# Counting rounds in pairs, and another order of the opening, in a graph attention layer

**Profile.** How to read it: one execution, slowest core, us unless ns; L and a number is a source line. 1 busy time by engine, 2 the same in 40 slices (tenths; PEclk the granted TensorE clock), 3 DMA queues, 4 the chain that set the end, 5 groups by cost and what they waited for, 6 DMA issues and landing times. The chain is left out here.

```text
span 1102.2 us, 16387 instructions
## 1 busy us (share of the span) xinstructions
PE 1069.4 (97%) x5563; PEld 872.7 (79%) x5563; DVE 520.5 (47%) x974; ACT 325.2 (30%) x534; POOL 45.2 (4%) x119
## 2 busy tenths in 40 slices
PE   6799999989999999999999999999999999999996
PEld 4587877767888888888888888888888888888885
DVE  5687867524033444422344444134444422455667
ACT  5334354421322222242222223322222232222322
POOL 1200000000000000000000000000000000140000
PEclk9899999989999999999999999999999999999999
DMA  8395453210011111000111110101111100311121
GB/s 317 109 280 189 161 193 118 76 55 4 36 62 62 46 46 46 26 22 38 61 46 46 46 46 23 38 23 61 46 46 46 46 0 0 116 46 46 47 84 56
DMA packets 30698, 78.80 MB, mean 71 GB/s; under 512 B 3215, under 2 KB 13705, under 8 KB 27334
## 3 DMA queue, kind: packets, MB, share of 16 engines
q1 hardware_dynamic: 28966, 68.46, 19.0%
q0 software_dynamic: 1696, 9.90, 2.5%
HBM read 60.97 MB, written 17.38 MB: 71 GB/s over the span
## 5 line engine op out<-in xcount | busy, mean ns | idle before, releaser
L69 PE MATMUL sps<-hT_hi,qt_hi 128*128 128x512 f32 (+1 forms) x480 | 178.4, 372 | 0.0
L71 PE MATMUL sps<-hT_hi,qt_lo 128*128 128x512 f32 (+1 forms) x480 | 169.9, 354 | 0.0
L70 PE MATMUL sps<-hT_lo,qt_hi 128*128 128x512 f32 (+1 forms) x480 | 169.1, 352 | 0.0
L69 PE MATMUL wps<-g_hi,pt_hi 128*128 128x512 f32 (+1 forms) x400 | 157.0, 393 | 0.0
L70 PE MATMUL wps<-g_lo,pt_hi 128*128 128x512 f32 (+1 forms) x400 | 156.0, 390 | 0.0
L71 PE MATMUL wps<-g_hi,pt_lo 128*128 128x512 f32 (+1 forms) x400 | 155.9, 390 | 0.0
L1095 DVE TENSOR_TENSOR pt_lo<-tps,pt_hi 128x512 fp32r<-128x512 f32 (+1 forms) x120 | 66.5, 557 | 166.4 <-ACT pt_hi L980 89.4
L980 ACT CAST pt_hi<-tps 128x512 fp32r<-128x512 f32 (+1 forms) x120 | 57.3, 481 | 265.9 <-PE tps L836 265.9
L71 PEld LDWEIGHTS sps<-hT_hi,qt_lo 128*128 128x128 f32 x480 | 90.8, 189 | 13.5
L70 PEld LDWEIGHTS sps<-hT_lo,qt_hi 128*128 128x128 f32 x480 | 91.2, 190 | 10.8
L69 PEld LDWEIGHTS sps<-hT_hi,qt_hi 128*128 128x128 f32 x480 | 90.9, 189 | 10.5
(11 more groups left out here) (221 smaller groups left out, 1575.4 us busy)
## 6 DMA issues: line engine op xcount, KB each, us to landing
logs_in<-log_counts SPq DMA_DIRECT2D x40, 625.0 KB, 3.9
log_counts<-log_round SPq DMA_DIRECT2D x40, 157.0 KB, 3.1
raw<-in_Wv SPq DMA_DIRECT2D x4, 1024.0 KB, 5.0
raw<-in_Ws SPq DMA_DIRECT2D x4, 1024.0 KB, 6.2
M_all<-m_out SPq DMA_DIRECT2D x16, 256.0 KB, 3.2
A_all<-o_a SPq DMA_DIRECT2D x16, 256.0 KB, 3.2
a_raw<-A_all POOLq DMA_DIRECT2D x4, 1024.0 KB, 5.1
raw<-in_Wl SPq DMA_DIRECT2D x3, 1024.0 KB, 8.4
```

The lines of the kernel that those rows point to most:

```text
L69: nc.tensor.matmul(out, l_hi, r_hi, start=start, stop=False, skip_group_check=True)
L70: nc.tensor.matmul(out, l_hi, r_lo, start=False, stop=False, skip_group_check=True)
L71: return nc.tensor.matmul(out, l_lo, r_hi, start=False, stop=stop, skip_group_check=True)
```

**Starting point.**

| what | value |
| --- | --- |
| time, median of 3 runs | 1104.38 us (1103.98 to 1105.28) |
| profiled execution: its time, its span | 1103.92 us, 1102.2 us |
| busy share of the span: PE, DVE, ACT, POOL | 97%, 47%, 30%, 4% |
| DVE busy in 60 to 80, 80 to 100, 100 to 120 us | 16.96, 13.73, 16.75 of 20 us |
| mean of a 512-column matmul, L69 into `sps` | 0.372 us |
| PE's first matmul; `fold_and_count`'s last one starts | 6.92 us; 229.37 us |

**Reference program.**

```python
h = jnp.maximum(_layernorm(x, axis=-1), 0.0)
q = (h @ Wq + bq).reshape(n, H, 512)
k = (h @ Wk + bk).reshape(n, H, 512)
v = (h @ Wv + bv).reshape(n, H, 512)
alpha = jnp.einsum('ehc,ehc->eh', q[dst], k[src]) / np.sqrt(512)
ex = jnp.exp(alpha - jax.ops.segment_max(alpha, dst, num_segments=n)[dst])
attn = ex / jax.ops.segment_sum(ex, dst, num_segments=n)[dst]
agg = jax.ops.segment_sum(attn[:, :, None] * v[src], dst, num_segments=n).reshape(n, H * 512)
x_attn = agg + h @ Wskip + bskip
y = x_attn @ Wlin + blin + x_attn[:, :512]
out = x + gamma * (y - mean(y)) / sqrt(var(y) + 1e-05) + beta
```

**Modification.** The first loads go out on two queues, in two parts each. 14 matmuls on zeros run before the first product. The bias rows are prepared before the scalar constants ("picks"), which go behind the first round's one-hots, and the conversion of the edges goes behind the split of Wlin. GpSimd writes the first eight windows' keys before its all-reduce. `HEAD_START` is 62 instead of 42, "turn" and "dots" come later in a head, rounds are counted two in a row with both rounds' items behind them, and a round's bank is opened with 2 columns instead of 314. In `attend` TensorE no longer waits for its own products to tell GpSimd that a buffer is read; GpSimd waits for the products itself.

```diff
+WARM = 14
...
-        items += [(("uw", h, 0), 16)] + ([(("dots", 0, 0), 1)] if h == 0 else [])
-        items += [(("A", h, 0), 12), (("turn", h, 0), 2)]
-        items += [(("A", h, m), 12) for m in range(1, KT)] + [(("vs", h, 0), 8), (("B", h, 0), 12)]
+        items += [(("uw", h, 0), 16)] + [(("A", h, m), 12) for m in range(KT)]
+        items += [(("vs", h, 0), 8), (("turn", h, 0), 2)] + ([(("dots", 0, 0), 1)] if h == 1 else [])
+        items += [(("B", h, 0), 12)]
...
-HEAD_START, TAIL = 42, 12
+HEAD_START, TAIL = 62, 12
...
-            for c in range(KT):
-                for n in range(2):
-                    m, h = LOADS[n]
-                    sp.dma_start(raw[n][:, c, :], io[NAMES[m]][h][:, c, :]).then_inc(first_in[n][c], 16)
...
+            sp.dma_start(raw[0][:, 0, :], io[NAMES[m]][h][:, 0, :]).then_inc(first_in[0][0], 16)
+            sp.dma_start(dst_i[:, :], io["dst"]).then_inc(dst_in, 16)
+            sp.dma_start(raw[0][:, 1:KT, :], io[NAMES[m]][h][:, 1:KT, :]).then_inc(first_in[0][1], 16)
...
+            for w in range(WIN_SLOTS):
+                iota(win_iota[:, w, :], [[1, P]], w * P).then_inc(win_keys, 1)
             pool.wait_ge(vals_done, 1)
             nc.gpsimd.partition_all_reduce(...).then_inc(rng_done, 1)
-            for w in range(NW):
-                if w >= WIN_SLOTS:
-                    pool.wait_ge(win_done, (w - WIN_SLOTS) // KW + 1)
+            for w in range(WIN_SLOTS, NW):
+                pool.wait_ge(win_done, (w - WIN_SLOTS) // KW + 1)
                 iota(win_iota[:, w % WIN_SLOTS, :], [[1, P]], w * P).then_inc(win_keys, 1)
...
+            for c in range(1, KT):
+                first_lo_of(c)
+            prepare_biases()
             add_eye()
             split_lo(2)
-            prepare_biases()
...
             split_lo(3)
+            dve.wait_ge(src_in, 16)
+            nc.vector.tensor_copy(dstf[:, :], dst_i[:, :])
...
                 if r == 0:
                     split_lo(4)
+                    prepare_picks()
...
+            pe.wait_ge(zero_done, 1)
+            for _ in range(WARM):
+                nc.tensor.matmul(wbank[0][:, 0:KW * SB], zero16[:, 0:P], zero16[:, :], start=True, stop=True)
...
-                if c == 1:
+                if c == 0:
                     pe.wait_ge(consts, 1)
                     pe.wait_ge(dw_done, 1)
...
-                nc.tensor.matmul(bank[:, 0:KW * SB], zero16[:, 0:P], zero16[:, :], start=True, stop=False,
+                nc.tensor.matmul(bank[:, 0:2], zero16[:, 0:P], zero16[:, 0:2], start=True, stop=False,
                                  skip_group_check=True)
...
-                for item in WORK[r + 1]:
+            for r in range(0, ROUNDS, 2):
+                count_round(r)
+                count_round(r + 1)
+                for item in WORK[r + 1] + WORK[r + 2]:
                     work(item)
...
-                    pool.wait_ge(m_used, h)
+                    pool.wait_ge(w_done[1], use(h - 1, 11) + 1)
...
-                pool.wait_ge(a_used, h + 1)
+                pool.wait_ge(w_done[1], use(h - 1, 21) + 1 if h else START)
...
-                pe.wait_ge(w_done[1], use(h, 11) + 1)
-                pe.sem_inc(m_used, 1)
...
-                pe.wait_ge(w_done[1], use(h, 21) + 1)
-                pe.sem_inc(a_used, 1)
```

More of the change, by code:

```diff
@@ L46 @@
 assert all((n * BLK_MUL) >> BLK_SHIFT == n // SB for n in range(N)) and N * BLK_MUL < 1 << 24
-CONSTS = 9
+CONSTS = 8
+WARM = 14
 SCALE = float(D) ** -0.5
@@ L209, in fold_and_count @@
         raw_in = [sem(f"raw_in{j}") for j in range(RAWS)]
-        first_in = [[sem(f"first_in{j}{c}") for c in range(KT)] for j in range(2)]
-        pad_done, consts, tiny_done = sem("pad_done"), sem("consts"), sem("tiny_done")
+        first_in = [[sem(f"first_in{j}{c}") for c in range(2)] for j in range(2)]
+        pad_done, consts, tiny_done, zero_done = sem("pad_done"), sem("consts"), sem("tiny_done"), sem("zero_done")
         step_d, dw_done, gt_done, vals_done, rng_done = (sem("dve_step"), sem("dw_done"), sem("gt_done"),
@@ L217, in fold_and_count @@
                                                                sem("w_lo_done"), sem("eye_added"))
-        bias_ready = sem("bias_ready")
+        bias_ready, picks_ready = sem("bias_ready"), sem("picks_ready")
         m0_done, m0_taken = sem("m0_done"), sem("m0_taken")
@@ L259, in store_logs @@
                 sp.dma_start(rows, logs[r % LOG_SLOTS][:, :, :]).then_inc(logs_stored[r % LOG_SLOTS], 16)
-            for c in range(KT):
-                for n in range(2):
-                    m, h = LOADS[n]
-                    sp.dma_start(raw[n][:, c, :], io[NAMES[m]][h][:, c, :]).then_inc(first_in[n][c], 16)
-                if c == 0:
-                    sp.dma_start(dst_i[:, :], io["dst"]).then_inc(dst_in, 16)
-                    sp.dma_start(src_i[:, :], io["src"]).then_inc(src_in, 16)
+            m, h = LOADS[0]
+            sp.dma_start(raw[0][:, 0, :], io[NAMES[m]][h][:, 0, :]).then_inc(first_in[0][0], 16)
+            sp.dma_start(dst_i[:, :], io["dst"]).then_inc(dst_in, 16)
+            sp.dma_start(raw[0][:, 1:KT, :], io[NAMES[m]][h][:, 1:KT, :]).then_inc(first_in[0][1], 16)
             load(2)
@@ L271, in _ @@
             load(3)
+            sp.dma_start(src_i[:, :], io["src"]).then_inc(src_in, 16)
             load(4)
@@ L313, in iota @@
                                       allow_small_or_imprecise_dtypes=True)
+            nc.gpsimd.memset(zero16[:, :], 0.0).then_inc(zero_done, 1)
             nc.gpsimd.memset(xs[:, NT - 1, :], 0.0).then_inc(pad_done, 1)
@@ L327, in _ @@
             iota(iota_col[:, :], [[1, SBP]]).then_inc(consts, 1)
-            nc.gpsimd.memset(zero16[:, :], 0.0).then_inc(consts, 1)
             nc.gpsimd.memset(tiny[:, :], NONE).then_inc(tiny_done, 1)
+            for w in range(WIN_SLOTS):
+                iota(win_iota[:, w, :], [[1, P]], w * P).then_inc(win_keys, 1)
             pool.wait_ge(vals_done, 1)
@@ L381, in take @@
                 last.then_inc(prod_free, 1)
+            m, h = LOADS[1]
+            act.dma_start(raw[1][:, 0, :], io[NAMES[m]][h][:, 0, :]).then_inc(first_in[1][0], 16)
+            act.dma_start(raw[1][:, 1:KT, :], io[NAMES[m]][h][:, 1:KT, :]).then_inc(first_in[1][1], 16)
             for c in range(KT):
                 for n in range(2):
-                    act.wait_ge(first_in[n][c], 16)
+                    act.wait_ge(first_in[n][min(c, 1)], 16)
                     nc.scalar.copy(w_hi[n][:, c, :], raw[n][:, c, :]).then_inc(first_hi, 1)
@@ L450, in prepare_biases @@
                 dve.wait_ge(bias_in, 64)
-                dve.wait_ge(consts, 4)
+                dve.wait_ge(consts, 2)
                 for n, (group, at) in enumerate(((0, 0), (1, 2), (2, 0), (2, 2))):
@@ L454, in prepare_biases, with prepare_picks @@
                     step(nc.vector.tensor_copy(hi, bias[:, n, :]))
-                    nc.vector.tensor_tensor(lo, bias[:, n, :], hi.bitcast(F32), ALU.subtract)
+                    last = nc.vector.tensor_tensor(lo, bias[:, n, :], hi.bitcast(F32), ALU.subtract)
+                last.then_inc(bias_ready, 1)
+            def prepare_picks():
+                dve.wait_ge(consts, 4)
                 step(nc.vector.tensor_scalar(quarter[:, :], row_number[:, :], 32.0, None, ALU.is_ge))
@@ L468, in prepare_biases @@
                 nc.vector.tensor_reduce(bkq4[:, :], bkq[:, :].rearrange("p (h c) -> p h c", h=H), AX_X,
-                                        ALU.add).then_inc(bias_ready, 1)
+                                        ALU.add).then_inc(picks_ready, 1)
             first_lo_of(0)
@@ L509, in _ @@
             split_lo(3)
+            dve.wait_ge(src_in, 16)
+            nc.vector.tensor_copy(dstf[:, :], dst_i[:, :])
+            step(nc.vector.tensor_copy(srcf[:, :], src_i[:, :]))
+            step(nc.vector.tensor_scalar(blk_i[:, :], srcf[:, :], float(BLK_MUL), None, ALU.mult))
+            step(nc.vector.tensor_scalar(blk_i[:, :], blk_i[:, :], BLK_SHIFT, None, ALU.arith_shift_right))
+            step(nc.vector.tensor_copy(blk[:, :], blk_i[:, :]))
             for k in range(2):
@@ L649, in work @@
                 elif kind == "dots":
+                    pe.wait_ge(picks_ready, 1)
                     last = nc.tensor.matmul(out[:, 0:H], ones[:, :], bkq4[:, :], start=True, stop=True)
@@ L683, in _, with count_round @@
                 pe.reg_mov(turn, 1)
-            for r in range(ROUNDS):
+            def count_round(r):
                 bank = wbank[r % 2]
@@ L744, in attend @@
         m_in, a_in, logs_in, row_in, x_in = sem("m_in"), sem("a_in"), sem("logs_arrived"), sem("row_in2"), sem("x_in2")
-        m_used, a_used, logs_used = sem("m_used"), sem("a_used"), sem("logs_used")
+        logs_used = sem("logs_used")
         w_done = [sem(f"w_done{b}") for b in range(2)]
@@ L802, in _ @@
                 if h > 0:
-                    pool.wait_ge(m_used, h)
+                    pool.wait_ge(w_done[1], use(h - 1, 11) + 1)
```

(6 more changed lines are left out.)

**Effect.** The kernel needs nearly the same time, 0.41% less.

The changed kernel takes 1099.8 us (median of 9 runs, 1097.3 to 1102.3) against 1104.3 us (9 runs, 1103.7 to 1106.0): ratio 0.9959, 95% interval 0.9945 to 0.9972. It is 4.5 us faster, where 12.4 us were forecast (1092, range 1087 to 1098). Its runs also scatter over 5 us, twice as wide as before.

What follows compares the result with a forecast made beforehand. TensorE, 97% busy, was taken to bound the kernel. Terms of 6 + 3.5 + 1.8 + 2.7 = 14 us, less about 1.5 us for bubbles, gave 1104.4 - 12.5 = 1092 us, range 1087 to 1098.

Steps and rivals of the forecast that it cites:

- fewer switches between counts and products: In the rounds: pairing halves the switches between counts and products, 20 times 0.09 us, 1.8 us.
- bubbles: In the paired rounds: about 1.5 us taken back, for one-hots needed in bursts and TensorE's sequencer fetching four counts in a row.
- a rival: In each pair TensorE waits about 0.8 us for later windows, 16 us in all, giving about 1107 us; slower: chance 0.02.
- the first pair's fourth window: In the opening: ready at about 43.5 us, its third window standing behind a 2.3 us split and the moved preparation.
- the keys issued ahead of the all-reduce: In the opening: with the first eight keys issued ahead, one-hots begin near 35 us instead of 42.1.
- the wait of 3.9 us for the bias rows: In the opening: TensorE's 3.9 us wait, held by scalar preparation that the change moves away, can be won.
- the products of Wv and Wlin: In the opening: the products of V and L wait until about 28.4 us for their split.
- opening a bank with 2 columns instead of 314: In the rounds: perhaps 0.09 us of the zero matmul's 0.14 us goes, 40 times, 3.5 us.
- the drains of the attention: In the attention: two drains of each head, 1.9 and 1.2 us, vanish with the removed waits, about 2.7 us.
- the opening: Before and in the first rounds: at 44 us the new kernel should stand 6 us ahead.

Runs made afterwards that it cites:

- ten slots: The changed kernel, rounds in pairs, with 10 slots for one-hots instead of 6 and 12 for the windows' keys instead of 8: 1099.9 us, ratio 0.9961.

**Why the change gave 4.5 us and not the 12.4 us forecast.**

**The main cause is the pairing itself.** With everything else of the change kept and each round counted alone, the kernel took 1086.9 us: pairing costs 12.9 us. The prediction had it win 1.8 us by fewer switches between counts and products, and set 1.5 us aside for bubbles, the waits of TensorE in front of four windows in a row. The failed step is that allowance: 1.5 us against about 14.6 us (12.9 plus the 1.7 that fewer switches did bring). The prediction also named a rival, TensorE waiting about 0.8 us in each pair for the third and fourth windows with the clock falling at some. That is what happened, though in 6 of 20 pairs and above all in the first.

The other half of the failed step is when the first pair's fourth window is ready: 43.5 us was forecast, and its counts started at 48.6 us. What that did can be estimated from the traces, with 0.23 us for a matmul of 512 columns and 0.43 us for the counts of a window. At 44 us the changed kernel had started 112 such matmuls and the counts of 2 windows, 26.6 us of work, and the kernel before 88 and 1, 20.7 us: 5.9 us ahead, where 6 were forecast. At 62 us it was 33.7 us of work against 34.5 us. The whole lead was gone by the end of the first pair and its items.

What pairing does can be read from the two traces. In the first part (weight products and counts) TensorE's idle time behind its first matmul is 17.2 us with pairs and 6.0 us without, 11.2 us more; 7.1 us of that arise before 53 us, and 4.2 us later. Then comes the clock: it falls inside the wait of 6.7 us, and behind that wait the granted clock is the lower level of the two, 1.2 GHz, for 14 us. The windows view (busy time of PE, PEld, DVE, ACT, POOL, then the granted clock as a share of 2.4 GHz, the DMA share and GB/s), with pairs and then without:

```profile
39.00:46.80 7.80, 1.12 (x16) 0.98 (x15) 4.77 (x13) 7.52 (x6) 0.43 (x2) 0.81 0.84 250
46.80:60.90 14.10, 13.23 (x43) 8.94 (x44) 11.77 (x16) 1.43 (x4) 0.42 (x2) 0.50 0.10 34
```

```profile
39.00:45.20 6.20, 5.24 (x37) 3.52 (x36) 3.68 (x11) 5.90 (x4) 0.44 (x2) 1.00 0.78 218
45.20:48.20 3.00, 3.00 (x8) 1.97 (x6) 1.82 (x4) 2.42 (x5) 0.00 (x0) 0.50 0.68 259
```

In those 14 us stand 22 matmuls of 512 columns, each 0.20 us slower (0.43 against 0.23 from start to start), 4.4 us, and about 1.5 us more in the counts and the small matmuls; without pairs it is 7 matmuls, 1.4 us. So 11.2 us of idle time, 4.5 us of clock, less 1.7 us for 19 switches saved, make 14.0 of the 14.7 us between the ends of the two first parts (233.07 and 218.36 us). The attention takes back 1.4 us of them, for without pairs seven of its first matmuls run at half pace and with pairs none; the profiled executions are 13.3 us apart. The Trainium skill (TensorE: Matmul & The Clock Gate, "What's actually happening") says that the throttled state is the default and that activity releases it; by that rule, the trace agrees in part: with pairs the clock was low behind the idle stretch and came back during work, at 60.9 us. But without pairs it was low from 45.2 us on, behind a stretch of 6.2 us in which TensorE was busy for 5.2 us, the last 2.2 us without a gap.

The opening pair and the later ones both count. The one-hots for round 1 stood behind a split of 2.3 us and the preparation of scalar constants; with ten slots, putting those windows first took the kernel from 1099.9 to 1094.2 us, 5.7 us. The prediction had the fourth window at 43.5 us; it came at 48.6 us, because of 2.8 us that no row of before shows (between 42.9 and 45.6 us VectorE starts nothing, with pairs and without), because the two windows' one-hots then started 1.85 us apart (45.62 and 47.47 us) and not 1.03 us as before, and because the first one-hots began 0.9 us later than put.

In later pairs 2.3 us of waits came from VectorE being late by a window or two, and 2.8 us the profile calls issue: TensorE waited for nothing that it shows. An example of the changed kernel, VectorE and then TensorE:

```profile
157.29 0.56 DVE L550 TENSOR_TENSOR hot_key<-win_iota,key 125x768 f16<-125x768 int16 x1 [0.98 <-issue]
...
159.74 0.56 DVE L550 TENSOR_TENSOR hot_key<-win_iota,key 125x768 f16<-125x768 int16 x1 [1.30 <-issue]
```

```profile
157.03 1.00 PE L712 MATMUL wbank<-hot_col,hot_key 125*128 125x157 f16 x12
158.49 0.59 PE L712 MATMUL wbank<-hot_col,hot_key 125*128 125x157 f16 x6 [0.42 <-DVE hot_col L556]
160.91 0.59 PE L712 MATMUL wbank<-hot_col,hot_key 125*128 125x157 f16 x6 [1.83 <-DVE hot_col L556]
```

And the last pair, where the one-hots were long there:

```profile
221.05 1.00 PE L712 MATMUL wbank<-hot_col,hot_key 125*128 125x157 f16 x12
...
221.92 0.16 PE L702 MATMUL wbank<-zero 125*128 125x2 f16 x1
222.24 0.59 PE L712 MATMUL wbank<-hot_col,hot_key 125*128 125x157 f16 x6 [0.16 <-issue]
223.34 0.59 PE L712 MATMUL wbank<-hot_col,hot_key 125*128 125x157 f16 x6 [0.51 <-issue]
```

Here two windows start 1.10 us apart, though the counts of one take 0.43 us. A reading that no run tests by itself is that TensorE had run out of instructions fetched ahead, which a single round between products hides: there its two windows run without a gap. More slots do not help (1099.9 us with ten), so that their number is not the cause.

With ten slots and round 1's windows first, 7.3 us are left above the kernel without pairs. The two traces say where: TensorE waits 6.7 us for one-hots against 0.9 us, and 2.5 us that the profile calls issue in front of counts, against none. The clock has no share: behind the first counts 5 matmuls of 512 columns run at half pace there, and 7 without pairs. VectorE's windows start 1.9 us apart there and without pairs alike (medians of all 80), and four of them in a row need more than two; what sets that pace was not tested. Nor do all pairs lie equally: with the first round alone and the pairs shifted by one, the kernel took 1102.4 us, against 1099.8 us with the change's pairs.

**The other steps of the prediction.**

- That the keys issued ahead of the all-reduce would let one-hots begin near 35 us: they began at 35.9 us.
- That the wait of 3.9 us for the bias rows would go: it went; the products of Wv and Wlin start at 28.0 us against the forecast 28.4 us.
- That opening a bank with 2 columns instead of 314 would bring 0.09 us a round: 0.10 us.
- That one switch fewer saves 0.09 us: from start to start, without idle time and with those at half pace put at 0.23 us, the 512-column matmuls of the first part take 157.5 us with pairs and 159.2 us without, 1.7 us for 19 switches, as forecast.
- That the drains of the attention would bring 2.7 us: with that part alone the kernel became 5.0 us faster. A drain is TensorE's wait for its own products; the view of waits books 3.1 us for the eight. The term was mis-sized because that view leaves out part of a drain: 0.65 and 0.45 us from start to start, 4.4 us in all. Five matmuls less at 1.2 GHz at the start of the attention, 1.0 us, make up the rest. In the changed kernel it is twelve less, 2.4 us, so that its attention is 7.2 us shorter.
- Not in the sum: the new first loads. The first product started at 8.3 us instead of 6.9, and M was done 2.3 us later. With the old loads put back the time was 1098.8 us, within the scatter, and the products behind M (head 0's Wq times Wk) wait for a split in either case. The Trainium skill (Trainium Kernel Development and Optimization, "Key Constraints") says that DMAs from different engines' queues interleave on the same 16 DMA engines and that several queues save issue time only; by that, the trace agrees, in that the second queue brought neither chunk earlier: with two queues the two first chunks were cast from 6.3 us on, with one queue the first at 3.7 us and the second at 5.3.

Without pairs the first part ends at 218.4 us, 11.4 us ahead of before. The prediction's terms for it, bubbles left out, are 6 us for the opening, 3.5 for the narrow bank and 1.8 for switches, 11.3 us. The closeness is partly luck: a kernel without pairs does not save the 1.8 us for switches, and M comes 2.3 us later.

**What to carry to other kernels.**

Before grouping several steps that depend on another engine, ask when the last of their inputs is there, and compare with when it was needed one by one: here the switches saved were worth 1.7 us, and the waits and the low clock behind them about 14.6 us. An independent item in an in-order queue is only a filler while it stands in front of the wait. A wait on one's own results costs more than the view of waits books; measure it from start to start, with and without.

**What the hardware showed that was not expected.**

- 14 small matmuls on zeros ahead of the first product, until 5.6 us (6.2 us in the kernel with ten slots), did not always help. When the first product followed 1.2 us later, in the kernel with the old loads, the products ran at full pace from the start (0.34 us to the second matmul, then 0.23 us). When it followed 2.4 us later, in the kernel with ten slots, the first four ran at full pace and the next ones 0.43 us apart, the granted clock being the lower level from 9.7 to 13.1 us. When it followed 2.8 us later, in the changed kernel, they started 0.59 us and then 0.43 us apart until 12.8 us, and the zero matmuls bought nothing. One trace each; whether the gap alone decides was not tested.
- How long the clock stays low is not fixed. Behind waits of 6.7 to 7.0 us at the same place, the 512-column matmuls were at half pace until 60.5 us in the changed kernel and until 53.1 us in the one with ten slots. The kernels with long waits also scatter more: 1097.1 to 1107.3 us with ten slots, 1086.5 to 1088.3 us with all rounds alone.
- VectorE started nothing for 2.8 us after the last scalar preparation, in pairs and alone (42.85 to 45.62 and 42.9 to 45.66 us); in the traces of the three other kernels with this order it was 2.1 to 2.9 us. The profile calls it issue; its cause was not tested.
